# A DLRM tower: the first table's second half loaded from another queue, the last unit picked for the whole batch, and tile 2's h1 steps moved ahead of the last grams

**Trace summary.** The page is one execution under the profiler, slowest core; times in us unless marked ns, Lnnn a source line. Parts: engine busy times, 40 slices in busy tenths (PEclk is TensorE's granted clock), DMA queues, the critical chain, the costliest instruction groups (busy, mean ns, idle before and its releaser), DMA issues.

```text
span 100.9 us, 3165 instructions
## 1 busy us (share of the span) xinstructions
PE 94.3 (93%) x1318; PEld 82.6 (82%) x1318; DVE 62.5 (62%) x148; ACT 59.6 (59%) x107; POOL 62.9 (62%) x79
## 2 busy tenths in 40 slices
PE   3998699999999999999999999999999999989990
PEld 3956388888888888899998999988997889979870
DVE  0699995999999999994005430717161550596220
ACT  5264988499599699799670198325904571354010
POOL 3487777777777877777777777777777710055000
PEclk9999999999999999999999999999999999999999
DMA  2899968979686111699211221122112110000000
GB/s 54 259 373 389 402 243 239 374 208 421 167 315 206 55 52 55 119 369 276 54 52 52 58 58 52 52 60 57 58 55 62 58 39 0 6 3 0 6 0 1
DMA packets 6611, 13.53 MB, mean 134 GB/s; under 512 B 2181, under 2 KB 2821, under 8 KB 6597
## 3 DMA queue, kind: packets, MB, share of 16 engines
q1 hardware_dynamic: 4532, 9.34, 27.1%
q0 software_dynamic: 1920, 3.94, 13.2%
q10 hardware_dynamic: 144, 0.05, 0.2%
HBM read 13.32 MB, written 0.00 MB: 132 GB/s over the span
## 4 chain that ended last, share of the span: by engine, by line
PE 82%; DMA 7%; DVE 3%; SPq 2%; issue 2%; ACT 1%; DVEq 0%
PE gram L764 23%; PE gram L822 14%; PE h_ps L852 8%; PE h_ps L875 8%; DMA table<-in_picks_dram 7%; PE tr L799 6%; PE h_ps L785 5%; PE gram L785 4%; PE gram L733 4%; PE gram L740 4%; PE gram L852 2%; PE h_ps L842 2%; DVE table L339 2%; ACT table_hi L377 1%; PE gram L892 1%
## 5 line engine op out<-in xcount | busy, mean ns | idle before, releaser
L357 POOL DMA_INDIRECT rows<-in_tbl_dram,ids_sb x60 | 59.5, 991 | 20.1 <-issue 17.7
L547 DVE TENSOR_SCALAR onehot<-ids_row,row_of 128x1024 fp32r<-128x1024 int16 (+1 forms) x46 | 28.7, 686 | 2.0 <-DMA ids_row<-in_ids_picked_dram 2.0
L563 DVE COPY_PREDICATED table<-masks_sb,gram 128x192 f32<-128x192 int32 x16 | 5.9, 368 | 24.6 <-ACT table L440 24.3
L764 PE MATMUL gram<-onehot,table_hi 128*128 128x512 f32 x50 | 19.8, 395 | 0.0
L764 PE MATMUL gram<-onehot,table_lo 128*128 128x512 f32 x50 | 19.5, 390 | 0.0
L558 DVE TENSOR_TENSOR table_lo<-table,table_hi 128x512 fp32r<-128x512 f32 (+1 forms) x22 | 14.7, 706 | 1.4 <-ACT table_hi L377 1.4
L822 PE MATMUL gram<-xT 128*32 128x27 f32 (+1 forms) x768 | 15.0, 204 | 0.4
L822 PEld LDWEIGHTS gram<-xT 128*32 128x32 f32 (+1 forms) x768 | 13.4, 118 | 2.1 <-issue 1.4
L377 ACT CAST table_hi<-table 128x1024 fp32r<-128x1024 f32 (+1 forms) x10 | 10.6, 1091 | 5.9 <-DMA table<-in_picks_dram 2.4
L764 PEld LDWEIGHTS gram<-onehot,table_lo 128*128 128x128 f32 x50 | 9.4, 188 | 1.9
L764 PEld LDWEIGHTS gram<-onehot,table_hi 128*128 128x128 f32 x50 | 9.4, 188 | 1.9
(11 more groups left out here) (51 smaller groups left out, 117.8 us busy)
## 6 DMA issues: line engine op xcount, KB each, us to landing
table<-in_picks_dram SPq DMA_DIRECT2D x8, 512.0 KB, 5.7
ids_row<-in_ids_picked_dram SPq DMA_DIRECT2D x5, 256.0 KB, 7.1
table<-in_picks_dram SPq DMA_DIRECT2D x2, 640.0 KB, 6.1
table<-in_w_dram SPq DMA_DIRECT2D x1, 1024.0 KB, 5.7
rows<-in_tbl_dram,ids_sb POOLq DMA_INDIRECT x60, 3.5
table<-in_picks_dram SPq DMA_DIRECT2D x2, 256.0 KB, 3.5
table<-in_w_dram SPq DMA_DIRECT2D x1, 512.0 KB
xdT<-in_x_dram SPq DMA_DIRECT2D x1, 256.0 KB, 9.2
```

The lines of the kernel that those rows point to most:

```text
L357: nc.gpsimd.indirect_dma_start(rows[:, t % 2, i, :], None, tables[GATHERED[i]], bass.IndirectOffsetOnAxis(ap=ids_sb[:, t, GATHERED[i]:GATH ...
L547: nc.vector.tensor_scalar(onehot[:, q % OH_RING, cols], ids_row[:, a + cols.start:a + cols.stop], row_of[:, c:c + 1], None, ALU.is_equal). ...
L764: last = nc.tensor.matmul(pick_ps[j % 2][:, n, :], table_of(tab, i)[:, c, :], onehot[:, q % OH_RING, n * BATCH:(n + 1) * BATCH], start=(c ...
```

**Timings so far.**

| what | value |
|---|---|
| median of three runs | 103.25 us (103.15 to 104.72) |
| profiled execution | 102.66 us, span 100.9 us |
| busy: PE / DVE / ACT / POOL | 94.3 / 62.5 / 59.6 / 62.9 us |
| granted clock | full in all 40 slices |
| share of the chain that ended last | PE 82%, DMA 7%, DVE 3% |
| PE: four transposes (one quad); a half tile's grams by pairs (chunk 0) | 0.44 us; 2.01 us |
| PE: eight matmuls of the dense step; of one pair step | 1.09 us; about 1.1 us |
| ACT takes a quad; takes 256 columns twice (`take_last`) | 0.57 us; 1.09 us |
| DVE's last one-hot columns of the units end, without a gap from 16.68 us on | 46.63 us |
| DVE onehot of unit 2, chunk 6, made; PE's first matmul with it | 24.47 us; 24.80 us |
| PE starts the grams of tile 3, chunk 0; ends them; starts tile 3's pair steps | 84.52; 86.53; 92.73 us |
| last moves of tile 3 end on ACT / POOL / DVE | 92.00 / 92.36 / 92.39 us |

**Task.**

```python
# ids: (512, 26); tables: (rows, 128) fp32; r_dense_x: (512, 128)
e = stack([tbl_f[ids[:, f]] for f in range(26)], axis=1)      # 512 x 26 x 128
combined = concatenate([e, r_dense_x[:, None, :]], axis=1)    # 27 features
interact = einsum('bfd,bgd->bfg', combined, combined)         # a gram per sample
z = interact[:, TRIU_I, TRIU_J]                               # 351 pairs
h = concatenate([z, r_dense_x], axis=1)                       # 479
h = maximum(h @ W_top1 + b_top1, 0)                           # 512
h = maximum(h @ W_top2 + b_top2, 0)                           # 256
y = h @ W_top3                                                # 512 x 1
```

**Change tried.** The first table's second half is issued by ACT's queue rather than SP's. ACT makes its one-hot columns of units 0 and 1 before the high parts of the tables behind them, and the second unit's high parts are multiplied table by table. `pick_last` is gone: the last unit goes through `pick`, for all 512 samples at once, and ACT takes it in two pieces, tile 0 and the rest. Tile 0's grams come after it, with fewer instructions between them and tile 0's h1 steps. Quads move by one place in several spots, and tile 2's h1 steps all stand ahead of tile 3's grams; DVE takes tile 2's h1 before it merges tile 3.

```diff
# SP's queue
             sp.dma_start(half_of(table, 0, 0), picks[:, 0:n, :]).then_inc(half_in, 16)
-            sp.dma_start(half_of(table, 0, 1), picks[:, n:2 * n, :]).then_inc(table_in[0], 16)
# ACT
-            make_first_hi()
+            act.dma_start(half_of(table, 0, 1), picks[:, n:2 * n, :]).then_inc(table_in[0], 16)
+            act.wait_ge(half_in, 16)
+            nc.scalar.copy(half_of(table_hi, 0, 0), half_of(table, 0, 0)).then_inc(half_hi_made, 1)
             act.wait_ge(row_f_made, 1)
             make_onehot(0)
+            act.wait_ge(table_in[0], 16)
+            nc.scalar.copy(half_of(table_hi, 0, 1), half_of(table, 0, 1)).then_inc(hi_made, 1)
+            make_onehot(1)
             make_hi(1)
             make_hi(2)
-            make_onehot(1)
...
+            def take_last(tiles):
+                act.wait_ge(chunk_taken, FIRST_CHUNK[LAST] + UNIT_CHUNKS[LAST])
                 a, n = UNITS[LAST][0], len(UNITS[LAST])
+                b = slice(tiles[0] * TILE, (tiles[-1] + 1) * TILE)
+                nc.scalar.copy(xT[:, b, a:a + n],
+                               pick_ps[LAST % 2][:, 0:n, b].rearrange("p f b -> p b f")).then_inc(last_taken, 1)
...
-            take_last(0)
+            make_twice((2, 3))
+            take_last((0,))
             take_quad(1, 3)
-            make_twice((2, 3))
+            take_last((1, 2, 3))
+            take_quad(2, 0)
+            take_quad(2, 1)
             base(0, 0)
             base(0, 1)
-            take_last(1)
             moves(0, 0, n)
-            take_quad(2, 0)
-            take_quad(2, 1)
+            take_quad(2, 2)
             base(1, 0)
             take_h1(0)
-            take_quad(2, 2)
+            take_quad(2, 3)
             base(1, 1)
-            take_quad(2, 3)
...
+            take_h1(2)
             base(3, 0)
-            take_h1(2)
# DVE
-            merge_pairs(3, 0)
             take_h1(2)
-            merge_thirds(3, 0)
+            merge(3, 0)
# TensorE, pick_second
-                for c in range(UNIT_CHUNKS[j]):
...
+                for n, i in enumerate((a, b)):
+                    pe.wait_ge(hi_made, i + 1)
+                    for c in range(UNIT_CHUNKS[j]):
# TensorE, order
-            pick_last(0, range(0, 10))
+            pick(LAST)
             quad(1, 3)
-            pick_last(1, range(0, 2))
-            gram_half(0, 0)
-            pick_last(1, range(2, 6))
-            gram_half(0, 1)
-            pick_last(1, range(6, 10))
             quad(2, 0)
             quad(2, 1)
+            gram_half(0, 0)
+            h1_dense(0)
+            gram_half(0, 1)
+            quad(2, 2)
             gram_half(1, 0)
-            h1_dense(0)
             h1_step(0, 0)
             h1_step(0, 1)
             h1_step(0, 2)
-            quad(2, 2)
+            quad(2, 3)
             gram_half(1, 1)
             h2_half(0, 0)
             h2_half(0, 1)
-            quad(2, 3)
             quad(3, 0)
...
             h1_step(2, 0)
+            h1_step(2, 1)
             quad(3, 3)
-            h1_step(2, 1)
+            h1_step(2, 2)
             gram_half(3, 0)
-            h1_step(2, 2)
+            h2_half(2, 0)
             gram_half(3, 1)
-            h2_half(2, 0)
             h2_half(2, 1)
```

More of the change, by code:

```diff
@@ L180, in build @@
         y_ps = gram[1][:, 0, 0:QUARTER]
-        last_ps = [[pick_ps[LAST % 2][:, n, 0:2 * TILE] for n in range(2)],
-                   [h1_ps[n][:, 0:2, :].rearrange("p t b -> p (t b)") for n in range(2)]]
         ids_in = sem("ids_in")
@@ L203, in build @@
         chunk_taken = sem("chunk_taken")
-        last_picked = sem("last_picked")
         pick_taken = sem("pick_taken")
@@ L377, in make_hi @@
                 nc.scalar.copy(table_of(table_hi, i), table_of(table, i)).then_inc(hi_made, 1)
[L379 to L383, removed]
             def make_onehot(j):
@@ L405, in take_pick @@
                                pick_ps[j % 2][:, 0:n, :].rearrange("p f b -> p b f")).then_inc(pick_taken, 1)
-            def take_last(side):
-                act.wait_ge(last_picked, side + 1)
+            def take_last(tiles):
+                act.wait_ge(chunk_taken, FIRST_CHUNK[LAST] + UNIT_CHUNKS[LAST])
                 a, n = UNITS[LAST][0], len(UNITS[LAST])
-                for f in range(n):
-                    last = nc.scalar.copy(xT[:, side * 2 * TILE:(side + 1) * 2 * TILE, a + f], last_ps[side][f])
-                last.then_inc(last_taken, 1)
+                b = slice(tiles[0] * TILE, (tiles[-1] + 1) * TILE)
+                nc.scalar.copy(xT[:, b, a:a + n],
+                               pick_ps[LAST % 2][:, 0:n, b].rearrange("p f b -> p b f")).then_inc(last_taken, 1)
             def make_twice(tiles):
@@ L473, in _ @@
             act.dma_start(ids_sb[:, :, :], ids).then_inc(ids_in, 16)
-            make_first_hi()
+            n = CHUNKS[0] // 2
+            act.dma_start(half_of(table, 0, 1), picks[:, n:2 * n, :]).then_inc(table_in[0], 16)
+            act.wait_ge(half_in, 16)
+            nc.scalar.copy(half_of(table_hi, 0, 0), half_of(table, 0, 0)).then_inc(half_hi_made, 1)
             act.wait_ge(row_f_made, 1)
             make_onehot(0)
+            act.wait_ge(table_in[0], 16)
+            nc.scalar.copy(half_of(table_hi, 0, 1), half_of(table, 0, 1)).then_inc(hi_made, 1)
+            make_onehot(1)
             make_hi(1)
             make_hi(2)
-            make_onehot(1)
             make_hi(3)
@@ L726, in pick_second @@
                 j, (a, b) = 1, UNITS[1]
-                for c in range(UNIT_CHUNKS[j]):
[L728 to L732, removed]
+                for n, i in enumerate((a, b)):
+                    pe.wait_ge(hi_made, i + 1)
+                    for c in range(UNIT_CHUNKS[j]):
+                        onehot_there(j, c)
+                        q = FIRST_CHUNK[j] + c
                         nc.tensor.matmul(pick_ps[j][:, n, :], table_of(table_hi, i)[:, c, :],
@@ L768, in pick @@
                     last.then_inc(chunk_taken, 1)
[L770 to L790, removed]
             def quad(t, q):
@@ L805, in gram_half @@
                     pe.wait_ge(quad_taken, t * NQ + NQ)
-                    pe.wait_ge(last_taken, t // 2 + 1)
+                    pe.wait_ge(last_taken, min(t, 1) + 1)
                     pe.wait_ge(twice_made, min(t, 2) + 1)
@@ L810, in gram_half @@
                         pe.wait_ge(dense_taken, 1)
+                elif t == 0:
+                    pe.wait_ge(last_taken, 2)
                 if t >= 1:
@@ L830, in h1_dense @@
                     pe.wait_ge(dense_in, 16)
-                    pe.wait_ge(last_taken, 2)
                 elif t == TILES - 1:
```

**Forecast.** TensorE was taken to bound the kernel (busy 94.3 of 100.9 us). Terms -0.8 + 1.2 + 0.3 - 0.55 + 0.3 gave +0.45 us before rounding: 103.6 us, range 102.3 to 104.6 us.

**Effect.** Change in run time: +3.3%.

The changed kernel takes 106.17 us (median of six runs, 105.95 to 107.24) against 103.16 us before; the ratio is 1.033 (95% interval 1.027 to 1.038). The profiled execution took 106.33 us with a span of 104.6 us, 3.7 us more than the span before.

A forecast was written before the change was run, and what follows sets the result against it.

The forecast's parts named there:

- quad (2,1) was forecast to wait 0.3 us, for ACT: Before tile 0's h1 steps: quad (2,1) waits until ACT has taken tile 0's part and quad (1,3), about 0.3 us more.
- The head was forecast to gain 0.55 us: First loads to unit 2: loads issued some 0.4 us earlier, unit 1's high parts start earlier, DVE limits unit 2; 0.55 us gained.
- Picking the last unit at once was to save 0.8 us: Last unit on TensorE: 36 full matmuls (8.21 us) replace 72 half-width ones in four pieces (9.00 us); 0.8 us less.
- A gap of 1.2 us ahead of tile 0's h1 steps: Between tile 0's grams and pair steps: too little TensorE work left to cover merges and moves; gap of about 1.2 us.
- 0.3 us lost at the end, where tile 3's grams start one step later: At the end: tile 3's grams start 1.1 us later relative to its moves, so the moves end later; 0.3 us lost.
- The strongest way to the other side: Tile 0's gap is hidden and the head keeps its gain of over 1 us: about 101.5 us; faster by over 2%: 0.08.
- slower by over 2%: Whole kernel: the outcome of a time more than 2% above before, given a chance of 0.03.

**Why the prediction was wrong.**

The forecast was 103.6 us, within 2% of before; measured were 106.17 us.

**The main cause, which the forecast did not have: a quad ahead of its gathers.** GpSimd issues one gather after another from 3.7 us on, idle for only 0.3 us between them: a new one starts each 1.25 to 1.9 us up to about 50 us, and each 1.25 us from there. The 38th is the last that quad (2,1), the second quad of tile 2, needs. It starts at 53.6 us in the changed kernel and its rows land about 2.7 us later, at 56.3 us. Before, TensorE took this quad from about 58.3 us on, behind both halves of tile 0's grams. The change put it ahead of them, and TensorE works in order, so tile 0's grams started only at 56.9 us. With the head put back as it had been, TensorE came there 2.65 us early, waited those 2.65 us, and the kernel took 106.43 us. With the head put back and quads (2,1) and (2,2) moved behind that point it took 103.79 us (the ratio to the kernel before fell from 1.026 to 1.006), and with the quads moved alone in the changed kernel 104.34 us. That is about 2.2 of the 3.3% (1.033 to 1.011).

**The step that failed: quad (2,1) was forecast to wait 0.3 us, for ACT.** In the changed kernel's trace it waited 0.2 us by the matmul's row, with that label, and its weight load 0.43 us for the gathered rows, because the late head had brought TensorE there late; with the head put back it waited 2.65 us. Only ACT was asked for: the place of the quad was checked against the buffer it writes and not against the rows it reads. The needed numbers were in the trace before, in its timeline:

```profile
52.74 0.95 POOL L357 DMA_INDIRECT rows<-in_tbl_dram,ids_sb  x1 [0.30 <-issue]
...
57.74 1.04 PE L799 MATMUL tr<-ident,rows 128*128 128x128 f32 x8
```

The first row is the 38th gather; gathers took 2.4 to 2.8 us to land there, so its rows were in at about 55.2 us. The second row is quads (2,0) and (2,1), which came later than that. In the new order TensorE would come to quad (2,1) after the last unit (44.79 + 8.21 us) and two quads (0.33 + 0.44 us), at about 53.8 us, or 53.2 us with the gain forecast for the head. An estimate from these rows is a wait of 1.4 to 2.0 us in place of 0.3.

**The head was forecast to gain 0.55 us; it lost 2.4 us in the trace.** Unit 1's high matmuls started at 13.89 rather than 11.72 us, and the cast of unit 2's second table, which was to come earlier than 15.53 us, started at 15.7. Two things were missed. The first half of the table was cast at 5.08 rather than 3.99 us once the second half came from another queue at the same time; with the half back on SP's queue the cast was at 4.13, though the first half was issued at 1.27 us each time. The page "DMA: Bandwidth & Descriptors" of the Trainium skill (section "Queues, rings and completion order") says that a DMA engine takes turns among the queues it has work for; the later landing agrees. And ACT's relu for unit 1, moved ahead of the casts, waits for a slot of the one-hot ring: 3.31 us. With it behind the casts they ran at 8.19 rather than 12.81 us. Either cure brought unit 2 from 21.6 back to 19.2 to 19.8 us. But with either, with both, and with the whole old head the medians stayed at 105.87 us or more (ratios 1.018 to 1.026), since the gathers stood behind: TensorE then waited 1.2 to 2.65 us for rows. Once the quads were moved, the changed head cost about 0.5 us (104.34 against 103.79).

**Picking the last unit at once was to save 0.8 us.** It did: 8.20 us for 9.00 us.

**A gap of 1.2 us ahead of tile 0's h1 steps.** The mechanism was right: the steps started 3.8 us after the grams (3.6 forecast), and moves on ACT ended the wait. Its size was not: TensorE stood 0.70 us at that place. The forecast left out handoffs and small stops inside the work between (a quarter of a microsecond inside tile 1's grams alone).

**0.3 us lost at the end, where tile 3's grams start one step later.** Right: from the first pair step of tile 2 to that of tile 3 took 10.85 us after and 10.56 before.

**The strongest way to the other side** was sought in the direction of faster only. No way to slower by over 2% was named beside its chance of 0.03: all terms were sums over TensorE, ACT, DVE and the first loads, and the engine that gathers without a pause was in none of them.

What stays open: how late the changed head is in a typical run, since with the quads moved only one execution was traced and it was the slowest of four (105.53 against 104.07 to 104.59 us); why the head edits gave back between 0.7 and 1.4% by the ratio but at most 0.3 us by the medians; and how the last 0.6% divides among the gap in tile 0, the end, and a quad (3,0) that now waits 0.28 us.

**What to carry to other kernels.**

When a consumer is moved earlier in an engine's fixed order, list every producer it reads and the time at which each delivers, also those that were never waited for. An engine that issues without a pause (here GpSimd, the 38th gather at 52.7 to 53.7 us in all kernels) is a timetable: work out its n-th delivery and compare it with the new place. And when a trace shows a large early delay, undo it alone before believing it: a later wait can swallow most of what it gives back.

**What the runs showed of the hardware that was not expected.**

- A gather's row in the timeline ends well before its data is there: 0.94 us in the row, and 2.5 to 2.7 us from its start until TensorE could go on, in the four kernels in which it waited (53.48 to 56.16 us in the one with the old head). The page "Perfetto Trace Analysis" of the Trainium skill (section "DMA Instruction — SWDGE (GPSIMD)") says that the end shown is the last descriptor written, not the data moved; this trace agrees.
- Moving one load of 256 KB to a second queue made the load beside it land 0.6 to 1.1 us later (first cast at 5.08, 4.82 and 4.88 us in three kernels with two queues, 3.99 to 4.21 in five with one).
- After 2.65 us without a matmul at 53.5 to 56.2 us the granted clock went to 0.72 and 0.50 in the next four microseconds, and 64 gram matmuls took 3.57 rather than 2.08 us. Two of four runs of that kernel had a mean clock of 0.98, but so had four of 15 runs of the kernel before, so the idle time is not shown to be the cause.
